# The two broadcast rows of LayerNorm kept in bfloat16 instead of float32

**Trace summary.** The page is one execution under the profiler, slowest core; times in us unless marked ns, Lnnn a source line. Parts: engine busy times, 40 slices in busy tenths (PEclk is TensorE's granted clock), DMA queues, the critical chain, the costliest instruction groups (busy, mean ns, idle before and its releaser), DMA issues.

```text
span 1933.9 us, 19154 instructions; the slowest of 8 cores (1922.8 to 1933.9 us)
## 1 busy us (share of the span) xinstructions
PE 1586.8 (82%) x6776; PEld 667.9 (35%) x6912; DVE 648.3 (34%) x548; ACT 492.5 (25%) x513; POOL 451.0 (23%) x412
## 2 busy tenths in 40 slices
PE   0198877887878766797499999999999999999950
PEld 0043323332323222342044444444444444444410
DVE  0002367676767663112803021120303021120318
ACT  0011155556555553123310100001010100101070
POOL 5000055445445453001610010101000010100006
PEclk9999999889899998898599999999999999999985
DMA  9910111010101005552423554544245555422004
GB/s 118 158 30 1 37 29 33 11 23 12 22 12 22 1 1 93 113 134 53 73 41 61 88 88 87 87 68 72 53 73 85 87 88 87 81 47 48 1 1 174
DMA packets 45163, 115.62 MB, mean 60 GB/s; under 512 B 5392, under 2 KB 7440, under 8 KB 45072
## 3 DMA queue, kind: packets, MB, share of 16 engines
q0 software_dynamic: 39744, 96.49, 30.9%
q1 hardware_dynamic: 5328, 17.90, 2.4%
HBM read 202.45 MB, written 8.39 MB: 109 GB/s over the span
## 4 chain that ended last, share of the span: by engine, by line
PE 73%; DVE 8%; ACT 6%; another core or an unknown queue 5%; issue 3%; POOL 3%; DMA 1%; ACTq 0%; DVEq 0%; POOLq 0%
PE ps L892 23%; PE ps L870 22%; PE ps L761 5%; PE ps L622 5%; PE ps L630 4%; PE ps L509 4%; PE ps L363 3%; ACT slot L589 3%; POOL slot L594 3%; PE ps L387 3%; DVE slot L601 2%; DMA slot<-wo 1%; DVE slot L847 1%; DVE slot L940 1%
## 5 line engine op out<-in xcount | busy, mean ns | idle before, releaser
L870 PE MATMUL ps<-slot 128*128 128x512 bf16 x2008 | 449.9, 383 | 34.5 <-ACT slot L855 32.5
L892 PE MATMUL ps<-slot 128*128 128x512 bf16 x2006 | 441.1, 379 | 2.2
L900 DVE TENSOR_TENSOR slot<-slot,ps 128x1024 f32<-128x1024 f32 x112 | 136.8, 1222 | 633.7 <-PE ps L892 631.5
L589 ACT ACTIVATE slot<-ps 128x1024 bf16<-128x1024 f32 x256 | 257.1, 1020 | 196.6 <-PE ps L509 127.2
L870 PEld LDWEIGHTS ps<-slot 128*128 128x128 bf16 x2048 | 199.6, 98 | 284.8 <-issue 47.3
L892 PEld LDWEIGHTS ps<-slot 128*128 128x128 bf16 x2048 | 200.4, 98 | 241.6
L594 POOL TENSOR_TENSOR slot<-slot 128x1024 f32<-128x1024 f32 x96 | 224.1, 2334 | 182.1 <-ACT slot L589 174.8
L878 ACT ACTIVATE slot<-ps,b0fm 128x1024 bf16<-128x1024 f32 x64 | 71.3, 1114 | 750.6 <-PE ps L870 750.6
L606 DVE TENSOR_TENSOR slot<-slot 128x1024 f32<-128x1024 f32 x144 | 189.7, 1317 | 141.0 <-ACT slot L589 136.6
L630 PE MATMUL ps<-slot 128*128 128x512 bf16 x502 | 166.5, 414 | 84.8 <-ACT slot L589 52.6
L509 PE MATMUL ps<-slot 128*128 128x512 bf16 x501 | 162.0, 411 | 1.1 <-issue 0.6
(11 more groups left out here) (80 smaller groups left out, 869.0 us busy)
## 6 DMA issues: line engine op xcount, KB each, us to landing
slot<-w POOLq DMA_DIRECT2D x128, 256.0 KB, 13.8
slot<-w POOLq DMA_DIRECT2D x64, 512.0 KB, 16.1
slot<-xT POOLq DMA_DIRECT2D x32, 256.0 KB, 39.4
slot<-wq POOLq DMA_DIRECT2D x16, 512.0 KB, 5.2
slot<-xT SPq DMA_DIRECT2D x16, 512.0 KB, 6.3
slot<-wo POOLq DMA_DIRECT2D x16, 512.0 KB, 6.1
outT<-slot SPq DMA_DIRECT2D x16, 512.0 KB, 2.8
slot<-wv POOLq DMA_DIRECT2D x16, 128.0 KB, 60.7
```

The costliest lines, as they stand in the source:

```text
L589: em.op("sc", (lambda ptlo=ptlo, sb=sb: SC.activation(pt_s["bf"][:, ptlo:ptlo + Q], PT[sb][:, 0:Q], AF.Exp, scale=SCALE)), reads=[PS[2 * s ...
L870: grp.add((lambda ncl=ncl, qb=qb, dc=dc, par=par: T.matmul(PT[par][:, qb * QBW:(qb + 1) * QBW], w0_ap(dc, ncl * 128, (ncl + 1) * 128), x1b ...
L892: grp.add((lambda dc2=dc2, qb=qb, ncl=ncl, par=par: T.matmul(PT[2 + par][:, qb * QBW:(qb + 1) * QBW], w1_s[ncl]["bf"][:, dc2 * 128:(dc2 + ...
L900: em.op("dv", (lambda dc2=dc2, par=par: DV.tensor_add(racc[dc2]["f32"][:, 0:Q], racc[dc2]["f32"][:, 0:Q], PT[2 + par][:, 0:Q])), reads=av_ ...
```

**Old kernel.**

- time, median of 2 runs: 1936.47 us (1935.66 to 1937.27)
- time of the profiled execution: 1935.48 us
- its span on the slowest core: 1933.9 us
- TensorE busy: 1586.8 us (82%)
- VectorE busy: 648.3 us (34%)
- ScalarE busy: 492.5 us (25%)
- GpSimd busy: 451.0 us (23%)
- L847 and L851, VectorE, 11 each (first LayerNorm): 24.1 and 21.3 us
- L940 and L944, VectorE, 11 each (second LayerNorm): 24.1 and 21.3 us
- L847 and L851, GpSimd, 5 each: 16.7 and 15.8 us

**Computes.**

```python
def _layernorm(x, axis=-1, eps=1e-5):
    m = jnp.mean(x, axis=axis, keepdims=True)
    v = jnp.var(x, axis=axis, keepdims=True)
    return (x - m) / jnp.sqrt(v + eps)

x = _layernorm(x + _L0_attn_ref(x, W_q, W_k, W_v, W_o), axis=-1)   # 16 heads, 4 K/V heads, rope
x = _layernorm(x + _L0_ffn_ref(x, W0, bias0, W1, bias1), axis=-1)  # 2048 -> 8192 -> 2048, gelu
```

**Change tried.** ScalarE writes A and B as bfloat16, and the multiplications and additions read them so. `racc` stays float32.

```diff
-        em.op("sc", (lambda: SC.activation(ab_s[0]["f32"][:, 0:Q], PT[0][:, 0:Q],
+        em.op("sc", (lambda: SC.activation(ab_s[0]["bf"][:, 0:Q], PT[0][:, 0:Q],
                                            AF.Copy)),
               reads=[PS[0], PS[1]], writes=[bab[0]])
-        em.op("sc", (lambda: SC.activation(ab_s[1]["f32"][:, 0:Q], PT[1][:, 0:Q],
+        em.op("sc", (lambda: SC.activation(ab_s[1]["bf"][:, 0:Q], PT[1][:, 0:Q],
                                            AF.Copy)),
               reads=[PS[2], PS[3]], writes=[bab[1]])
...
         em.op(eng, (lambda E=E, dc=dc: E.tensor_mul(
             racc[dc]["f32"][:, 0:Q], racc[dc]["f32"][:, 0:Q],
-            ab_s[0]["f32"][:, 0:Q])),
+            ab_s[0]["bf"][:, 0:Q])),
             reads=[racc[dc]["buf"], bab[0]], writes=[racc[dc]["buf"]])
         em.op(eng, (lambda E=E, dc=dc: E.tensor_add(
             racc[dc]["f32"][:, 0:Q], racc[dc]["f32"][:, 0:Q],
-            ab_s[1]["f32"][:, 0:Q])),
+            ab_s[1]["bf"][:, 0:Q])),
             reads=[racc[dc]["buf"], bab[1]], writes=[racc[dc]["buf"]])
```

**Outcome.** Run time stayed within half a per cent, down by 0.24%.

| | before | after |
|---|---|---|
| time, median | 1937.74 us (14 runs) | 1932.87 us (15 runs) |
| ratio, after to before | | 0.9976, 95% interval 0.9967 to 0.9984 |
| time of the profiled execution | 1935.48 us | 1932.35 us |
| its span on the slowest core | 1933.9 us | 1930.8 us |
| VectorE busy | 648.3 us | 644.0 us |

The ratio says that the kernel became 0.24% faster: 0.0024 x 1937.7 = 4.7 us, between 3.1 and 6.4 us.

The account below looks back on a forecast made before the run. The prediction took VectorE's chain in the two LayerNorm stages, slowed by turns with GpSimd, to hold back the first feed-forward matmuls and last stores. Its terms summed to 0 us per stage: 1936 us, no change, range 1929 to 1942 us.

Parts of the forecast that it names:

- the sum: Both LayerNorm stages: no gain from VectorE, GpSimd, the turns or ScalarE's copies, together 0 us per stage.
- GpSimd gains nothing either: LayerNorm stages: GpSimd's float32 operation, 3.32 us less VectorE's 1.22, is 2.1 us; attention's bfloat16 form takes 2127 ns.
- VectorE itself gains nothing: LayerNorm stages: VectorE's operation with a bfloat16 second operand takes 1225 ns at the median, as in float32.
- the taking of turns stays: LayerNorm stages: VectorE and GpSimd still wait for each other with a bfloat16 operand, so no gain there.
- a price of 37 us on its end: Both LayerNorm stages: if bfloat16 freed VectorE from waiting, 18.5 us less per stage, 1899 us; faster by over 2%: 0.01.
- about one operation of the other engine more: Attention stage: longest bfloat16-operand operations, 2065 and 3187 ns, include a wait of about one operation of the other engine.
- the slower case: LayerNorm stages: GpSimd's twenty operations each cost 1.06 us more, VectorE waits for all; 1958 us; slower by over 2%: 0.01.
- ScalarE's copies cost the same: LayerNorm stages: ScalarE's copies into the two row tiles take 1.02 us as float32, 1020 ns writing bfloat16.

**Why the prediction was right on the time and wrong on GpSimd.**

**The time.** The forecast was no change, 1936 us, with a range of 1929 to 1942 us; the median came to 1932.87 us, inside it. But the kernel did become faster, by 4.7 us (3.1 to 6.4), where the sum had said 0 us per stage.

**The main cause.** A GpSimd multiplication or addition of 128x1024 float32 takes 2.34 us when its second operand is float32 and 2.12 us when that is bfloat16, measured in one kernel with VectorE kept out of the way. VectorE and GpSimd take turns in both LayerNorm stages, so VectorE, whose chain ends both stages, waits 0.22 us less at each of its nine slowed operations: its slowed multiplications went from 3.36 to 3.14 us. That is 2.0 us in each stage (47.85 to 45.85 us, and 47.81 to 45.83 us), and 4.0 us in all. With only GpSimd reading bfloat16, the first stage took 45.84 us and the kernel 1932.57 us against 1936.43; with only VectorE reading bfloat16 that stage took 47.84 us, as before the change.

**The step that failed: "GpSimd gains nothing either".** The trace before had a row for the bfloat16 form without contention (2127 ns in the attention stage) but none for the float32 form: all ten of GpSimd's operations in each LayerNorm overlap one of VectorE's. The prediction took 1.22 us, VectorE's whole row, from GpSimd's 3.32 us and got 2.1 us, the same as the bfloat16 form. The row holds less of VectorE's time than that. Two operations of each engine passed in 929.15 - 922.59 = 6.56 us, between the starts of two of VectorE's multiplications before the change, so one of each in 3.28 us:

```profile
922.59 3.36 DVE L847 TENSOR_TENSOR slot<-slot 128x1024 f32<-128x1024 f32 x1
...
929.15 3.36 DVE L847 TENSOR_TENSOR slot<-slot 128x1024 f32<-128x1024 f32 x1
```

With GpSimd's measured 2.34 us, VectorE's share is 3.28 - 2.34 = 0.94 us, not 1.22. After the change the pace is 6.12 us (922.60 to 928.72), and 6.12 / 2 - 2.12 = 0.94 us again. So the subtraction put GpSimd's float32 operation 0.24 us too low, as much as the effect that it was to rule out. The forecast of the time held only because that effect is small: 0.22 us times nine operations times two stages is 4.0 us, and the range reached 7 us below 1936.

**Right: VectorE itself gains nothing.** Alone it took 1.22 to 1.23 us with either type, also in the kernel with the engines apart.

**Right: the taking of turns stays.** The forecast had put a price of 37 us on its end, by which the time would have been 1899 us. VectorE's slowed multiplication still took 3.14 us beside GpSimd against 1.22 us alone. One of its grounds was read too generously: it took the longest additions of the attention stage with a bfloat16 operand, 2.07 us on VectorE and 3.19 us on GpSimd, as "about one operation of the other engine more". On GpSimd that is 1.06 us more, near VectorE's 1.22 us; but on VectorE it is only 0.84 us more, where GpSimd's operation takes 2.13 us. These rows showed that the engines hinder each other with bfloat16 too, and not for how long. The Trainium skill says under "SBUF — State Buffer", section "Who interferes with whom", that a VectorE instruction with two SBUF inputs contends with a GpSimd instruction that reads SBUF, and calls the contention an exclusive lock. The rows agree that the two take turns, though an operation of each costs 3.28 us together, 0.28 us less than the two alone. The operand's type didn't end the turns.

**Right: the slower case did not come.** It had GpSimd 1.06 us slower with bfloat16, and 1958 us; GpSimd was 0.22 us faster.

**Right: ScalarE's copies cost the same.** 1.02 us in either type.

Why GpSimd is faster on the narrower operand is not shown by any run. The Trainium skill, "GPSIMD Engine Reference", section 3.1, lays the pace of a two-input operation to its reads, which take turns at one port; fewer bytes to read would fit that, but the section has no figure for mixed types. It gives 4497 ns for an addition of 2048 float32 elements. Half of that, an estimate for 1024, is 2.25 us; here they took 2.34 us.

**What to carry to other kernels.**

Where two engines take turns at something, a row's duration is its own work and part of the other's, and the work alone can't be had by taking away the other's whole row. Take the pace of a pair of operations, or find a row without contention in exactly the same types; if there is none, give the difference an uncertainty of a few tenths of a us and multiply it by the number of operations on the path. And a narrower operand can pay through the engine that isn't on the path, when the engine that is on it waits for it.

**What was not expected of the hardware.**

GpSimd's time changes when only the second operand's type does, with result and first operand still float32: 2.34 us with float32 against 2.12 us with bfloat16 for 128x1024, 9% less. VectorE's does not, 1.22 us in both. And while the two take turns, an operation of each costs 3.28 us with float32 operands, 0.28 us less than the 2.34 + 1.22 us that they take alone, and 3.06 us with bfloat16 ones, again 0.28 us less.
